# A pre-norm transformer block: feed-forward weights made ternary in mid-attention, projections of batch 0 moved into the last attention steps

### Which function is being tuned?

```python
x = x + attention(layernorm(x))       # x: (2, 1024, 512) f32, 32 heads of 16
x = x + ffn(layernorm(x))
# attention: q, k, v = x@wq.T, x@wk.T, x@wv.T; softmax(q k^T / 4) v; then @ wo.T
def bitlinear(x, w, scale):            # wg, wu: (1376, 512), wd: (512, 1376)
    w_mean = mean(abs(w))
    w_q = clip(round(w / (w_mean + EPS)), -1, 1)
    return einsum('...i,oi->...o', x, w_q * w_mean * scale)
# ffn: xq = int4_quant(x) (scale: mean of |row|); gate = relu(bitlinear(xq, wg))**2
#      inter = int8_quant(bitlinear(xq, wu) * gate) (scale: max of |row|); bitlinear(inter, wd)
```

### What was edited?

- The gate and up weights are no longer loaded, summed and rounded in the beginning, nor the down weights in the last superunit. Each of the three is loaded in two halves at units 13, 18 and 23 and the ones after, its sum of absolute values is taken on ScalarE one unit later, its mean at units 16, 21 and 26, and it is rounded and clipped on GpSimd at units 17, 22, 27 and the ones after. ScalarE and VectorE did the rounding before.
- In the beginning all 16 input tiles have buffers of their own and are loaded ahead of everything but the projection weights; the transposes of the second batch come two at a time among the value products, and scores come in twos.
- The denominators and numerators of batch 0 are loaded at unit 27, not in the last superunit; their inverse is taken at its step 0, not 8.
- The output projections of tiles 0 to 7 are made in the last 16 steps of attention, two of four groups of heads per step; residual and statistics of these tiles and the rounding of tiles 0 and 1 follow at once on VectorE.

```diff
-EARLY_TRANSPOSES = {8: 8, 10: 12}
+EARLY_TRANSPOSES = {4: 8, 5: 10, 6: 12, 7: 14}
-MEAN_BANK = (3, 3, 7)
+MEAN_BANK = (7, 6, 7)
+WEIGHT_LOADS = (13, 18, 23)
+WEIGHT_SUMS = (14, 19, 24)
+WEIGHT_MEANS = (16, 21, 26)
+WEIGHT_ROUNDS = (17, 22, 27)
+TAIL = 16
...
+        def job_pieces(unit, r):
+
+            cuts = (0, 0, 0, 0, 3, 6, 8, 10, 12) if unit in WEIGHT_MEANS else (0, 0, 0, 2, 4, 6, 8, 10, 12)
+            return range(cuts[r], cuts[r + 1])
+
...
                 pe_scoresT(pe, sup, step, 3)
+                if last and step >= TAIL:
+                    pe_attention_out(pe, (step - TAIL) // 2, range(step % 2 * 2, step % 2 * 2 + 2))
                 if r == 1 and at + 1 < UNITS:
                     pe_max_rows(pe, at + 1)
-                if last and step == 20:
-                    pe.wait_ge(rows_used, UNITS)
-                    pe_mean(pe, 2)
+                if r == 2 and at in WEIGHT_MEANS:
+                    pe_mean(pe, WEIGHT_MEANS.index(at))
...
+        def out_bank(t):
+            return t % 2 if t < BT else 0
+
+        def pe_attention_out(pe, t, groups=range(SPB)):
+
+            for g in groups:
+                if g == 0:
+                    pe.wait_ge(att_ready, t + 1)
+                    if t == 0:
+                        pe.wait_ge(wo_in, 64)
+                        pe.wait_ge(s_used, SUP_ITEMS * SUPERS)
+                    elif t < BT:
+                        pe.wait_ge(x2_ready, max(1, t - 1))
+                    else:
+                        pe.wait_ge(x2_ready, t)
+                last = nc.tensor.matmul(ps[:, out_bank(t), :], att[:, t % 2, g, :], wo[:, g, :],
                                         start=(g == 0), stop=(g == SPB - 1))
-            last.then_inc(o_psum, 1)
+                if g == SPB - 1:
+                    last.then_inc(o_psum, 1)
...
-                if p == -2:
-                    pe_attention_out(pe, 0)
-                    pe_attention_out(pe, 1)
-                elif p >= 0 and tile_at(p + 2):
+                if p + 2 >= BT and tile_at(p + 2):
                     pe_attention_out(pe, p + 2)
...
-                if last and step in (12, 14, 16, 18):
-                    act_abs(act, 2, (step - 12) // 2)
+                if r in (3, 6):
+                    for w in range(3):
+                        if at - WEIGHT_SUMS[w] in (0, 1):
+                            act_abs(act, w, 2 * (at - WEIGHT_SUMS[w]) + r // 6)
+                if last and step in (22, 24):
+                    act_abs_x(act, (step - 22) // 2)
...
             for k in range(4 * AHEAD):
                 dve_max(dve, 0, k // UNIT_ITEMS, k % UNIT_ITEMS)
                 if k in (1, 3):
-                    dve_ternary(dve, 0, GATE_ORDER[2 + k // 2], 2 + k // 2)
...
+                    dve_normalise(dve, 7 + k)
+                    dve_normalise(dve, 8 + k)
...
+                at, r = sup * 4 + step // KEYT, step % KEYT
+                if at in WEIGHT_MEANS:
+                    if r == 0:
+                        dve_total(dve, WEIGHT_MEANS.index(at))
+                    if r == 3:
+                        dve_factor(dve, WEIGHT_MEANS.index(at))
...
-                if last and step == 8:
+                if last and step == 0:
                     dve_reciprocal(dve, 0)
-                if last and step == 20:
-                    dve_total(dve, 2)
-                    dve_factor(dve, 2)
-                if last and step in (23, 25, 27, 29):
-                    dve_round(dve, 2, (step - 23) // 2)
-                    dve_ternary(dve, 2, (step - 23) // 2, (step - 23) // 2)
+            if last:
+                dve_tail(dve)
+
+        def dve_tail(dve):
+
...
+            for t in range(BT):
+                dve_x2(dve, t)
+                if t == 1:
+                    for w in range(3):
+                        dve.wait_ge(w_tern[w], 4)
+                    dve_centre(dve, 0)
+                    dve_centre(dve, 1)
+                if t in (4, 5):
+                    dve_quant(dve, t - 4)
...
+        def pool_ternary(pool, w, q):
+
+            if q == 0:
+                own_wait(pool, w_fac, w + 1)
+            own_wait(pool, w_abs, 4 * w + 4)
+            nc.gpsimd.tensor_scalar(raw(w, q), raw(w, q), wrec[:, w:w + 1], MAGIC, ALU.mult, ALU.add).then_inc(w_round[w], 1)
+            own_wait(pool, w_round[w], q + 1)
+            nc.gpsimd.tensor_scalar(ternq(w, q), raw(w, q), MAGIC, 1.0, ALU.subtract, ALU.min).then_inc(w_min[w], 1)
+            own_wait(pool, w_min[w], q + 1)
+            nc.gpsimd.tensor_scalar(ternq(w, q), ternq(w, q), -1.0, 1.0, ALU.max, ALU.mult).then_inc(w_tern[w], 1)
+
...
             norm_root(2)
-            for job in range(1, JOBS_AHEAD):
+            for job in (1, 2, 3):
                 pool_split_job(pool, job)
             rstds(2)
+            pool_split_job(pool, 4)
+            pool_split_job(pool, 5)
             rstds(3)
...
                     if unit == 0:
-                        sp_tail_loads(sp)
-                    if unit == 1:
-                        sp_num_in(sp, 0)
                         sp_rden_out(sp, 0)
-                    if unit == 2:
+                        sp.wait_ge(st_psum, (SUPERS - 1) * 4 * STEPS)
                         sp_rdn_in(sp, 0)
+                if at == UNITS - 5:
+                    sp_tail_loads(sp)
+                if at == UNITS - 3:
+                    sp_residual_loads(sp)
+                for w in range(3):
+                    if at - WEIGHT_LOADS[w] in (0, 1):
+                        sp_weight_half(sp, w, at - WEIGHT_LOADS[w])
...
-            for q in GATE_ORDER:
-                sp.dma_start(raw_g[q], wgT[q * P:(q + 1) * P, :]).then_inc(raw_in[0], 16)
-            sp.dma_start(raw_u.rearrange("p (k n) -> p k n", k=KT), wuT.rearrange("(k p) n -> p k n", p=P))\
-                .then_inc(raw_in[1], 16)
+            tiles(2)
+            tiles(3)
             sp_aux_rows(sp, 0)
-            tiles(2)
```

More of the change, by code:

```diff
@@ L136, in build @@
         hm = sb("hm", [P, 2, 4], F32)
+        fbag = sb("fbag", [P, TILES, 2], F32)
+        frstd = sb("frstd", [P, TILES], F32)
         def xin(t):
-            return XV[:, 3, t % 4 * HID:(t % 4 + 1) * HID] if 4 <= t < 8 else PB[:, 0, t % 4]
+            if t < 4:
+                return PB[:, 0, t]
+            if t < BT:
+                return XV[:, 3, (t - 4) * HID:(t - 3) * HID]
+            return XV[:, 2, (t - BT) * HID:(t - BT + 1) * HID]
         xnr = PB[:, 1]
[L144 to L147, removed]
         tern = [tg[:, :, :].rearrange("p k n -> p (k n)"), tu[:, :, :].rearrange("p k n -> p (k n)"),
                 td[:, :, :].rearrange("p k n -> p (k n)")]
+        QUARTERS = (INTER, INTER, DCOL // 4)
         DQ = DCOL // 4
         def raw(w, q):
[L154 to L158, removed]
+            n = QUARTERS[w]
+            return XV[:, (0, 3)[q // 2], q % 2 * n:(q % 2 + 1) * n]
         def ternq(w, q):
@@ L190, in build @@
         ps = ctx.enter_context(nc.psum_tensor("ps", [P, 8, 512], F32))
-        x_in = [sem(f"x_in{r}") for r in range(8)]
+        x_in = [sem(f"x_in{r}") for r in range(TILES)]
         s_in, wo_in = sem("s_in"), sem("wo_in")
-        raw_in = [sem(f"raw_in{w}") for w in range(3)]
+        raw_in = [[sem(f"raw_in{w}_{h}") for h in range(2)] for w in range(3)]
         consts, ident_ok, id_zero = sem("consts"), sem("ident_ok"), sem("id_zero")
@@ L335, in pe_job @@
                     pe.wait_ge(w_low, 5)
+                    if n - JOBS_AHEAD in WEIGHT_MEANS:
+                        pe.wait_ge(w_step, 3 * WEIGHT_MEANS.index(n - JOBS_AHEAD) + 1)
                 else:
@@ L435, in pe_superunit @@
                 pe_scoresT(pe, sup, step, 0)
-                if job_in(at) and r >= 2:
-                    for m in range(2 * r - 4, 2 * r - 2):
+                if job_in(at):
+                    for m in job_pieces(at, r):
                         pe_job(pe, job_in(at), m)
@@ L549, in _ @@
                 if t in EARLY_TRANSPOSES:
-                    for n in range(4):
+                    for n in range(2):
                         pe_tile_transpose(pe, EARLY_TRANSPOSES[t] + n)
@@ L553, in _ @@
                     pe_tile_values(pe, t, k)
[L554 to L558, removed]
+                    if k % 2 == 1:
+                        item = items(2)
+                        if item == 44:
+                            pe_max_rows(pe, 0)
             for sup in range(SUPERS):
@@ L567, in _ @@
             pe.wait_ge(w_fac, 3)
-            for p in range(-2, TILES + 1):
+            pe_xq_transpose(pe, 0)
+            for p in range(TILES + 1):
                 if tile_at(p):
@@ L627, in act_weights @@
                 .then_inc(w_high, 1)
-        def wsum_first(w, q):
-            return q == (GATE_ORDER[0] if w == 0 else 0)
         def act_abs(act, w, q):
[L633 to L639, removed]
-            nc.scalar.activation(ternq(w, q), raw(w, q), ACT.Abs, accum_out=wsum[:, w, q:q + 1]).then_inc(w_abs, 1)
```

(131 more changed lines are left out.)

89 lines of the change are left out of this document (24 added, 65 removed).

### Where does the old version spend its time?

One profiled execution on the slowest core, in us unless ns is written; L12 is line 12 of the kernel. 1 busy time (PEld: TensorE's weight loads), 2 busy tenths in 40 slices (PEclk: granted clock), 3 DMA queues, 4 the chain that ended last, 5 costly groups with the idle time before them and its releaser, 6 DMA issues.

```text
span 1106.0 us, 16495 instructions
## 1 busy us (share of the span) xinstructions
PE 993.5 (90%) x5789; PEld 278.5 (25%) x5806; DVE 862.5 (78%) x1544; ACT 779.8 (71%) x1404; POOL 139.8 (13%) x285
## 2 busy tenths in 40 slices
PE   5478999999999999999999999998878979999997
PEld 3122222222222222222221222221111114444443
DVE  6187579888889888988889888999963227878874
ACT  5344248888888888888888888888858525766665
POOL 3400000110102101111012010110000011112110
PEclk9879899999999999999999999999978568999999
DMA  9510011102101111111110210211453023111001
GB/s 358 177 51 1 1 29 34 35 26 71 40 21 48 48 41 49 35 41 46 51 35 20 63 54 20 50 44 35 133 189 87 9 91 91 48 39 57 21 20 39
DMA packets 37993, 64.90 MB, mean 59 GB/s; under 512 B 3606, under 2 KB 18966, under 8 KB 37654
## 3 DMA queue, kind: packets, MB, share of 16 engines
q1 hardware_dynamic: 37910, 63.85, 19.4%
HBM read 42.27 MB, written 21.23 MB: 57 GB/s over the span
## 4 chain that ended last, share of the span: by engine, by line
PE 67%; DVE 12%; ACT 10%; issue 7%; DMA 2%; SPq 1%; POOL 0%; ACTq 0%; POOLq 0%; DVEq 0%
PE ps L422 18%; PE ps L365 15%; DVE mx L930 9%; PE ps L401 8%; PE ps L343 8%; PE ps L463 5%; PE ps L307 5%; PE ps L486 4%; PE ps L510 3%; ACT PB L660 2%; ACT OS L666 1%; ACT nmT L671 1%; ACT PB L738 1%; DMA qk<-att_d 1%; ACT XV L716 1%
## 5 line engine op out<-in xcount | busy, mean ns | idle before, releaser
L930 DVE TENSOR_REDUCE mx<-ps 128x1 f32<-128x512 f32 x1024 | 644.7, 684 | 91.5 <-PE ps L365 91.2
L660 ACT ACTIVATE PB<-ps 128x512 f32<-128x512 f32 x1024 | 560.1, 595 | 146.5 <-PE ps L401 140.3
L365 PE MATMUL ps<-QK 48*128 48x512 f16 x1024 | 304.6, 389 | 34.4 <-DVE mx L930 34.1
L401 PE MATMUL ps<-QK 50*128 50x512 f16 x1024 | 299.8, 396 | 5.7 <-ACT PB L660 4.6
L422 PE MATMUL ps<-PB,Vg 128*32 128x512 f32 x2048 | 287.5, 635 | 0.7 <-ACT PB L660 0.7
L365 PEld LDWEIGHTS ps<-QK 48*128 48x128 f16 x1024 | 77.7, 93 | 392.9 <-DVE mx L930 303.8
L343 PE MATMUL ps<-XV,wqk 128*128 128x512 f16 x384 | 111.7, 387 | 14.1 <-ACT nmT L671 14.1
L1161 POOL TENSOR_SCALAR nmb<-nm 128x16 f16<-128x16 f32 x32 | 6.6, 205 | 630.8 <-DVE nm L935 630.8
L401 PEld LDWEIGHTS ps<-QK 50*128 50x128 f16 x1024 | 58.5, 95 | 43.9 <-ACT PB L660 42.2
L422 PEld LDWEIGHTS ps<-PB,Vg 128*32 128x32 f32 x2048 | 41.0, 110 | 110.7 <-ACT PB L660 95.5
L463 PE MATMUL ps<-wo,XV 128*128 128x512 f32 x128 | 60.2, 614 | 1.6 <-DVE wqk L960 0.9
(11 more groups left out here) (133 smaller groups left out, 652.8 us busy)
## 6 DMA issues: line engine op xcount, KB each, us to landing
parts_d<-spl SPq DMA_DIRECT2D x64, 128.0 KB
att_d<-OS SPq DMA_DIRECT2D x32, 256.0 KB
QK<-parts_d SPq DMA_DIRECT2D x48, 128.0 KB, 4.7
QK<-parts_d SPq DMA_DIRECT2D x16, 256.0 KB, 4.4
wqk<-x SPq DMA_DIRECT2D x16, 256.0 KB, 6.7
XV<-att_d SPq DMA_DIRECT2D x2, 2048.0 KB, 8.5
QK<-rden_d SPq DMA_DIRECT2D x8, 512.0 KB, 7.7
out<-PB SPq DMA_DIRECT2D x16, 256.0 KB, 2.0
```

Of the source, the lines that this page charges most:

```text
L365: nc.tensor.matmul(ps[:, at % S_BANKS, :], QK[rows, sup % 2, 2 * set_ + p, 0, half * HALF + qt * P:half * HALF + (qt + 1) * P], QK[rows, s ...
L401: nc.tensor.matmul(ps[:, T_BANK + n % T_BANKS, :], QK[rows, sup % 2, 2 * set_ + p, 1, kt * P:(kt + 1) * P], QK[rows, sup % 2, 2 * set_ + p ...
L660: nc.scalar.activation(PB[:, at % 3, 2 * (i % 2) + i // 2, :], ps[:, T_BANK + n % T_BANKS, :], ACT.Exp, scale=exp_reg).then_inc(probs, 1)
L930: nc.vector.tensor_reduce(mx[:, v % 2, idx, kh:kh + 1], ps[:, at % S_BANKS, :], AX.X, ALU.max).then_inc(s_used, 1)
```

### What were the times without the change?

| | |
|---|---|
| median of three runs | 1107.39 us (1103.1 to 1108.71) |
| profiled execution: own time, span | 1107.77 us, 1106.0 us |
| mean granted TensorE clock (share of full speed) | 0.946 |
| busy: TensorE, VectorE, ScalarE, GpSimd | 993.5, 862.5, 779.8, 139.8 us |
| DMA, mean | 59 GB/s, 64.90 MB in all |
| last superunit begins, ends | 782.8 us, 897.5 us |
| tail, one tile to the next (961 to 1066 us) | 11.7 us |

### What did the forecast say?

The prediction took most of attention as close to bound by TensorE and VectorE together, with engines waiting at the two ends. Terms of -24, +5, about -11, -14 and -13 us sum to -57: 1050 us, range 1032 to 1078.

### Did it help?

The edit saved 5.0% of the run time.

| | before | after |
|---|---|---|
| median of four runs (lowest to highest), us | 1106.04 (1103.1 to 1108.71) | 1050.08 (1049.26 to 1054.49) |
| ratio, 95% interval | | 0.9503 (0.9465 to 0.9541) |
| span of the profiled execution, us | 1106.0 | 1046.9 |
| mean granted clock | 0.946 | 0.983 |
| GpSimd busy, us | 139.8 | 274.3 |

What follows compares the result with a forecast made beforehand.

Steps and rivals of the forecast that it cites:

- Beginning: Start of the kernel: without feed-forward weight loads and rounding there, 16 us of a gap and 8 us of value products go, -24.
- the 16 us counted for them: Beginning of the kernel: the part counted as saved from VectorE's 19.26 us wait for GpSimd, behind stores among weight loads.
- the 8 us of the prediction: Beginning of the kernel: 8 us counted as saved on value products that ran at half clock.
- Middle: Middle of attention: GpSimd's rounding fits at 10 us per unit; ScalarE's sums and three mean round trips cost +5 us.
- the +5: Middle of attention: ScalarE's sums and three mean round trips delay the steps a little, +5 us.
- Last superunit: End of attention: first 16 steps 43 us without the denominator wait, last 16 steps 60 us with projections; about -11 together.
- TensorE has too little to do in the last 16 steps: Last 16 attention steps: little TensorE work gave a granted clock of 0.53; projections fill TensorE, 60 us at full clock.
- the 51.5 us of the prediction: Last 16 attention steps of the kernel before: time the prediction read from its profile, at a granted clock of 0.53.
- its forecast of 43 us: First 16 steps of the last superunit: 43 us instead of 63 once the wait on the 11.59 us denominator load goes.
- Tail: After attention: wait before first gate products shrinks from 16.6 to about 3 us, -14; six tiles near 9.5 us each, -13.
- The other side: Last 16 attention steps stay at half clock with projections, 118 us instead of 60, giving 1108 us; no separate chance given.

### Why the total was right and three of its four steps were not

The kernel got faster by 59.1 us between the spans because waits and work left its two ends. The beginning gave 43.6 us. The last superunit gave 26 us that the projections have no part in (the wait for the denominators went, 8 us, and the half clock of its last 16 steps, 19 us), and moving the projections into these steps gave only 6 us more. 19.1 us went back to the middle, where GpSimd rounds the weights too slowly. (The rest, 2.6 us, is a tail that was shorter even with the projections in it.)

**Beginning: foretold -24 us, measured -43.6.** The prediction counted 16 us for a gap in which VectorE waited for GpSimd behind stores and weight loads, and 8 us for value products at half clock. The step that failed is one that wasn't in the sum at all: the change also makes the early scores two at a time, and the prediction put this at nothing. A score uses 48 of the array's 128 rows, and two neighbouring ones lie on different halves; a pair took 0.32 us in the trace, and a single one 0.32 too. With single scores put back the kernel took 1065.75 us, and the beginning grew by 15.3 us, the largest part of this term that a run shows. That loads in this place hold the beginning is shown too: with 5.6 MB of idle loads put back into the queue of the changed kernel, GpSimd waited 13.5 us for stores (13.1 in the kernel before), the last value product came 8.3 us later, and the kernel took 1057.42 us, 7.3 more. That is half of the 16 us counted for them. The remaining 20 us (43.6 less 15.3 and 8.3) was not taken apart by a run. The trace of before has value products at half clock at 59.7 to 65.2, 71.7 to 75.0 and 106.2 to 119.6 us, and rounding by ScalarE and VectorE on its chain at 66.7 to 69.6 us (start us, duration us, what; three products took 0.75 us at full clock):

```profile
66.70 1.43 ACT QK L648
...
75.35 0.75 PE ps L307 x3
...
106.20 1.44 PE ps L307 x3
```

By the lengths of these pieces the half clock cost some 10 us before and some 2 in the changed kernel, and the rounding 2.9 us. This is an estimate from the two chains and not an experiment. It bears out the 8 us of the prediction, and leaves some 9 us of the beginning open.

**Middle: foretold +5 us, measured +19.1.** The prediction took GpSimd's price from a cast of 512 columns (621 ns, a multiply and add) and so found 1.7 us for each of three operations on 1376 columns, 10 us a unit. The multiply and add did take 1.41 us, but the min and the max took 4.85 us each: 22 us for two quarters, as much as a whole unit of 21.6 to 22.6 us. GpSimd then came late to the maxima of the next unit, and TensorE waited up to 4.7 us for it, six times. With add and multiply in place of min and max, on the same tiles and types, each of the two took 1.34 us, the stretch from unit 1 to unit 28 lost 14.7 of the 19.1 us, and the kernel ran in 1031.52 us. The failed step is the price: one operation's row was used for another operation. The 4.4 us left are the sums, for which the +5 was about right: with the clipping left out the six units with sums on ScalarE took 23.3 us and not 22.6, 4.2 us in all.

**Last superunit: foretold -11 us, measured -4.1.** The step "TensorE has too little to do in the last 16 steps, so its clock is at half, and the projections fill it" is wrong. With the projections put back into the tail these steps had less work than in either kernel and took 36.3 us at full clock, TensorE busy 82% of the time; with them they took 56.5 us, TensorE busy all the time. (In the kernel before, the 16 steps themselves ran from 841.9 to 897 us, 55.1 us; the 51.5 us of the prediction begin 4 us late.) What brought the half clock in the kernel before is not settled. ScalarE summed the down weights just there. Four such sums put back brought the half clock in the profiled run, 55.4 us for the same 16 steps, but by the times only in three of six runs, and the kernel without the sums was run only four times; so they are the likely cause and not a shown one. At half clock TensorE is the slower of the two engines (busy 24.7 of the 27.0 us of the last unit, ScalarE 14.1), and in that trace the clock stayed at 0.50 to the end of attention; why it does not rise is open. The wait for the denominators cost 8 us: with their inverse taken later in the kernel before, the unit concerned took 25.9 us and not 33.9, and the last steps of the profiled run were at half clock all the same. The first half of this superunit missed its forecast of 43 us too, by 7. With the clipping left out the second of its two units took 22.9 us and not 27.1, so that 4.2 us of the 7 are GpSimd's, still rounding the down weights; the rest is open.

**Tail: foretold -27 us, measured -30.5.** This step held in its size. The first gate products start 2 us after attention, not 17, and the six tiles without projections take 9.2 us each (9.5 foretold). But it is not VectorE alone that holds them: over these six tiles the chain lies for 18.5 us on VectorE, 12.3 on ScalarE and 11.9 on TensorE. Nor is the term what the projections are worth: they add 20.2 us to the last 16 attention steps, 1.7 us to the unit before, and take 27.9 us from the tail, which is 6.0 us net in the traces; by the medians 1056.3 us with them in the tail and 1050.08 without, 6.2 us.

**The other side**, that the last steps stay at half clock with the projections on them (1108 us), did not come: the clock was 1.00 through all 56.5 us.

That the forecast of 1050 us met 1050.08 us was luck. Two misses, 20 us too little gain in the beginning and 14 us too little loss in the middle, nearly cancelled, and so did two smaller ones, 7 us too much gain in the last superunit and 3.5 us too little in the tail.

### What carries over to other kernels?

Price an operation from a row of the same operation on the same engine, not from another operation scaled by its shape. An engine that does small urgent jobs between large idle ones must finish the large one before the next urgent one is due, so compare the sum of its work in one period with the period, and not with the whole time. Work moved into a stretch that looks idle is free only up to the pace that the stretch would have without what makes it idle: first remove the waits, then measure what is left to fill.

### What did the runs show of the hardware?

- GpSimd's two-step scalar operation over 1376 columns took 1.34 to 1.41 us with a multiply and an add (about 1 ns a column) and 4.85 us as soon as one step was a min or a max (3.5 ns a column), with bf16 or f32 input. The Trainium skill, GPSIMD Engine Reference, section 4.1 (Engine selection), says that one-input operations run there at roughly the line rate. The trace agrees for multiply and add, and not for min and max, where the measurement decides.
- Two 48-row matmuls of 512 columns, next to each other and on different halves of the array's rows, took 0.32 us together, as long as one alone between other work. The Trainium skill, TensorE: Matmul & The Clock Gate, Part 3 (The mechanism), says that matmuls placed on different row groups of the array overlap; the trace agrees.
- The same 16 steps, with the same instructions on TensorE, ran in 36.3 us at full clock and in 55.4 us at half, the latter with two more sums of 1.4 us on ScalarE in the first half. TensorE was busy 82% of the one and 91% of the other.
